# Two causal attentions on 64-key blocks with two heads on the partitions

## The diff under test

The scores of both layers are held with 64 keys on the partitions twice over: a pair of heads h2 = 0, 1 takes partitions 0 to 63 and 64 to 127. A pair has 256 + 192 + 128 + 64 = 640 columns (two heads had 768), and a batch element is five units of 1,024 columns. Each head's queries and keys stand on 48 rows of its half of the partitions, and a pair's scores are two products, one on each half. In layer 1 the ranks use buffer psS[0] and the scores psS[1]; the table of the queries is added to the ranks by TensorE in two bfloat16 parts, the maxima of a unit are one VectorE reduction, and the negated maxima are stored by a transfer into three more rows of the queries (the keys have ones there). Three units of five get their key table from VectorE, two from TensorE. Queries and keys have three buffers in place of two, and values four, written in padded form by ScalarE. The key and query tables are loaded in their final order, so the products with flip go, and GpSimd splits them into parts during layer 0. All steps are unrolled, and both scatters of tokens are issued in the last step. The moments and the normalisation of a step are made one step earlier.

```diff
...
+BLK = 64
+NB = T // BLK
+PAIRS = H // 2
 VW = 32
+UNITS = 5
+QKB, VB = 3, 4
...
+PAIR_BLOCKS = ((0, 0), (1, T), (3, 2 * T - BLK))
+RANK_BLOCKS = ((3, 0), (2, T), (0, 2 * T - BLK))
+TOTAL = 2 * B
...
+        key_table = tables[:, 0:TW].rearrange("p (a c) -> p a c", a=PAIRS)
+        key_parts = tables[:, TW:TW + 3 * TW // 2].bitcast(BF16).rearrange("p (k a c) -> p k a c", k=3, a=PAIRS)
+        query_parts = tables[:, 5 * TW // 2:7 * TW // 2].bitcast(BF16).rearrange("p (k a c) -> p k a c", k=2, a=PAIRS)
+        query_table = tables[:, 7 * TW // 2:9 * TW // 2].rearrange("p (a c) -> p a c", a=PAIRS)
...
+        qs = [sb(f"qs{u}", [P, PAIRS, T], BF16) for u in range(QKB)]
+        ks = [sb(f"ks{u}", [P, PAIRS, T], BF16) for u in range(QKB)]
+        vals = [sb(f"vals{u}", [P, NB, PAIRS, VW]) for u in range(VB)]
+        ones_pad = sb("ones_pad", [P, 2, VW])
...
+        probs = [wide_all[:, i * 1024:(i + 1) * 1024] for i in range(UNITS)]
...
-            body(base, True, False)
-            with engine.Fori(base + 1, base + NS - 2) as s:
-                body(s, False, False)
-            body(base + NS - 2, False, False)
-            body(base + NS - 1, False, True)
+        def steps(body, base=0):
+            for s in range(base, base + NS):
+                body(s, s == base, s == base + NS - 1)
...
+            def load(n):
+                if n >= QKB:
+                    sp.wait_ge(scored, UNITS * (n - QKB + 1))
...
+                        for h2 in range(2):
+                            at = BLK * h2 + row
+                            sp.dma_start(to[n % QKB][at:at + rows, :, :].rearrange("r a t -> r (a t)"),
+                                         bass.AP(tensor=scr.tensor,
+                                                 offset=scr.offset + (3 * (n % 4) + which[0]) * P * T + h2 * BLK * T,
+                                                 ap=[[PAIRS * T, DK], [step_of_parts, len(which)], [1, PAIRS * T]]))\
+                              .then_inc(qk_in[n % QKB], 16)
...
+            def load_maxima(m):
+                sp.wait_ge(negT_done, m + 1)
+                for h2 in range(2):
+                    at = BLK * h2 + HROWS
+                    to = qs[(m + B) % QKB][at:at + 3, :, :].rearrange("k a t -> k (a t)")
+                    sp.dma_start(to, mT[:, BLK * h2:BLK * (h2 + 1)]).then_inc(m_in, 16)
...
             def body(s, first, last):
+                if s + 1 < NS:
+                    keep(s + 1)
+                    spread(s + 1)
+                    load(2 * s + 2)
+                    fill_slots(s + 1)
+                    load(2 * s + 3)
+            steps(body)
...
             def body1(s, first, last):
+                n = 2 * s
+                if not last:
+                    keep(s + 1)
                     spread(s + 1)
+                    load(n + 2)
+                load_maxima(n + 1 - B)
+                if not last:
+                    load(n + 3)
+                    load_maxima(n + 2 - B)
+            steps(body1, NS)
...
+                    scatter0(0, NT)
...
-                    scatter1(0, EARLY1)
-                if not first:
-                    pad(s, 1, 8 * s)
-                    gates(s, 1, 2 * s)
...
+                    scatter1(0, NT)
+            steps(body1, NS)
...
-            scatter1(EARLY1, NT)
...
+            def clip(n, i):
+                dve.wait_ge(exp_done, UNITS * n + i + 1)
+                if i == 4:
+                    to = probs[i].rearrange("p (a c) -> p a c", a=8)
+                    top = bass.AP(tensor=cap[:].tensor, offset=cap[:].offset, ap=[[2 * T, P], [0, 8], [1, P]])
+                else:
+                    to = probs[i].rearrange("p (a c) -> p a c", a=2)
+                    top = bass.AP(tensor=cap[:].tensor, offset=cap[:].offset, ap=[[2 * T, P], [0, 2], [1, 2 * T]])
+                dve.scalar_tensor_tensor(out=to, in0=to, scalar=CLIP_LO, in1=top, op0=ALU.max, op1=ALU.min).then_inc(clipped, 1)
...
+            def add_bias(n, i):
+                if i not in ADDED:
+                    return
+                dve.wait_ge(scored, UNITS * n + i + 1)
+                dve.wait_ge(weighed, weighed_by(n - 1, i))
...
+                else:
+                    to = probs[i].rearrange("p (w c) -> p w c", w=2)
+                    for b, at in PAIR_BLOCKS:
+                        width = T - BLK * b
+                        p0 = pair_of(i, 0)
+                        last = dve.tensor_tensor(to[:, :, at:at + width], psS[1][:, :, at:at + width],
+                                                 key_table[:, p0:p0 + 3:2, 0:width], ALU.add)
+                last.then_inc(biased, 1)
...
+            def maxima(m, i):
+                dve.wait_ge(ranked, UNITS * m + i + 1)
+                dve.tensor_reduce(out=granules[:, 16 * i:16 * (i + 1)], in_=psS[0][:].rearrange("p a (g c) -> p (a g) c", c=BLK),
+                                  axis=AX.X, op=ALU.max).then_inc(maxed, 1)
+            def negate(m):
+                dve.wait_ge(maxed, UNITS * (m + 1))
...
+                dve.wait_ge(combined, 4 * (m + 1))
...
+                    ranks = not (last and u)
+                    m = n + u + 1 - B
+                    if ranks:
+                        maxima(m, 0)
+                    add_bias(n + u, 0)
+                    if ranks:
+                        maxima(m, 1)
+                    add_bias(n + u, 1)
+                    if not (first and u == 0):
+                        if last and u == 0:
+                            slots1()
+                        finish(1 - u, n + u - 1)
+                        add_out(n + u - 1)
+                    if u and s + 2 < 2 * NS:
+                        stream(s + 2 - NS)
+                        moments_of(s + 2)
+                    if ranks:
+                        maxima(m, 2)
+                    add_bias(n + u, 2)
+                    if u == 0 and not last:
+                        split(s + 1)
+                    if u and s + 2 < 2 * NS:
+                        normalise(s + 2)
+                    if ranks:
+                        maxima(m, 3)
+                    add_bias(n + u, 3)
+                    if ranks:
+                        maxima(m, 4)
+                        negate(m)
+                    add_bias(n + u, 4)
+                    if u and routes_now(s):
+                        choose()
+                    if u and last:
+                        blocks_and_weights()
+            steps(body1, NS)
...
+            def exps1(n, i):
+                if i in ADDED:
+                    act.wait_ge(biased, added_by(n, i))
+                    act.activation(probs[i], probs[i], ACT.Exp).then_inc(exp_done, 1)
+                else:
+                    act.wait_ge(scored, UNITS * n + i + 1)
+                    act.wait_ge(weighed, weighed_by(n - 1, i))
+                    act.activation(probs[i].rearrange("p (a c) -> p a c", a=2), psS[1][:], ACT.Exp).then_inc(exp_done, 1)
...
+            def score_unit(n, i, ps, rows, done):
+                qb, kb = qs[n % QKB], ks[n % QKB]
+                cells = []
+                if i < 4:
+                    for b, at in PAIR_BLOCKS:
+                        cells += [(w, pair_of(i, w), b, at) for w in range(2)]
+                else:
+                    cells += [(p % 2, p, 2, p // 2 * P) for p in range(PAIRS)]
+                begun = set()
+                for w, p, b, at in cells:
+                    width = T - BLK * b
+                    for h2 in range(2):
+                        r = BLK * h2
+                        last = pe.matmul(ps[r:r + BLK, w, at:at + width], kb[r:r + rows, p, BLK * b:BLK * (b + 1)],
+                                         qb[r:r + rows, p, BLK * b:T], start=(w not in begun), stop=True, skip_group_check=True)
+                    begun.add(w)
+                if done is not None:
+                    last.then_inc(done, 1)
+            def score(n, i):
+                c = UNITS * n + i
+                if i == 0:
+                    pe.wait_ge(qk_in[n % QKB], 192 * (n // QKB + 1))
+                if c >= 2:
+                    pe.wait_ge(exp_done, c - 1)
+                score_unit(n, i, psS[c % 2], HROWS, scored)
...
+                if k < 2:
+                    cells = [(b, at, [(k + 2 * g, 2 * k + g // 2, g % 2) for g in range(4)]) for b, at in PAIR_BLOCKS]
+                else:
+                    cells = [(2, None, [(2 * g + j, 4, j) for g in range(4)]) for j in range(2)]
+                for b, at, group in cells:
+                    width = T - BLK * b
+                    for part in range(2):
+                        to = part * T + BLK * b
+                        for g, (p, i, w) in enumerate(group):
+                            from_ = w * 2 * T + (p // 2 * P if at is None else at)
+                            stationary = vals[n % VB][:, b, p, :] if part == 0 else ones_pad[:, p % 2, :]
```

(179 more changed lines are left out.)

890 lines of the change are left out of this document (343 added, 547 removed).

## What the kernel has to compute

```python
# layer 0
scores = jnp.einsum('bhtd,bhsd->bhts', q, k) * SCALE
scores = jnp.clip(scores, -10.0, 10.0) + causal_mask
attn = jax.nn.softmax(scores, axis=-1)
out = jnp.einsum('bhts,bhsd->bhtd', attn, v)      # then Wout

# layer 1: only keys at 38 distances (0..32, 48, 64, 96, 128, 192) count
scores = jnp.einsum('bhnd,bhond->bhno', q, K_all) * scale + pos_bias.T[None, :, None, :]
scores = jnp.where(invalid, -jnp.inf, scores)
alpha = jax.nn.softmax(scores, axis=-1)
out = jnp.einsum('bhno,bhond->bhnd', alpha, V_all)
gate = jax.nn.sigmoid(x @ Wgate.T + bgate)
attn_out = flat(out) * gate @ Wout.T + bout
```

## Baseline

| quantity | value |
|---|---|
| time, median of 3 | 1155.18 us (1154.0 to 1162.87) |
| the profiled execution: time, span | 1156.15 us, 1154.2 us |
| PE busy | 866.6 us (75%) |
| VectorE (DVE) busy | 667.9 us (58%) |
| ScalarE (ACT) busy | 368.6 us (32%) |
| GpSimd (POOL) busy | 333.2 us (29%) |
| granted TensorE clock, mean | 0.887 |

### One profiled run, no edit

The page is one execution under the profiler, slowest core; times in us unless marked ns, Lnnn a source line. Parts: engine busy times, 40 slices in busy tenths (PEclk is TensorE's granted clock), DMA queues, the critical chain, the costliest instruction groups (busy, mean ns, idle before and its releaser), DMA issues.

```text
span 1154.2 us, 25310 instructions
## 1 busy us (share of the span) xinstructions
PE 866.6 (75%) x8874; PEld 614.4 (53%) x8874; DVE 667.9 (58%) x2325; ACT 368.6 (32%) x691; POOL 333.2 (29%) x357
## 2 busy tenths in 40 slices
PE   3877786776724478787878888886873899999990
PEld 2444454444514156565655665654651788887650
DVE  5676767768713368787878777878660122222342
ACT  2434444343401123333333333332330333333330
POOL 5221221212683211202030303031775000000775
PEclk9888879888867679998999899988996999999995
DMA  7644223442334402130312121231212566665332
GB/s 232 174 124 121 74 72 103 123 124 69 88 100 115 109 11 82 30 90 24 88 38 80 42 67 57 52 59 31 77 62 71 156 192 188 197 186 152 106 98 69
DMA packets 127647, 113.46 MB, mean 98 GB/s; under 512 B 10941, under 2 KB 111114, under 8 KB 124522
## 3 DMA queue, kind: packets, MB, share of 16 engines
q1 hardware_dynamic: 121322, 99.91, 30.6%
q0 software_dynamic: 6272, 12.86, 4.1%
HBM read 70.70 MB, written 37.83 MB: 94 GB/s over the span
## 4 chain that ended last, share of the span: by engine, by line
issue 40%; POOL 17%; PE 17%; DVE 11%; DMA 8%; SPq 5%; ACT 1%; POOLq 0%; DVEq 0%; ACTq 0%
POOL tables L643 5%; POOL x_slots L614 4%; DMA tables<-in_L_ffn_w 4%; PE psN L1738 4%; POOL x_slots L544 3%; PE psN L1401 2%; DVE psS L905 2%; PE psS L1728 2%; POOL rstd L485 1%; PE psS L1565 1%; SPq L396 1%; POOL k_parts L498 1%; DMA ks<-scr_k 1%; PE psA L1348 1%; DVE xn L680 1%
## 5 line engine op out<-in xcount | busy, mean ns | idle before, releaser
L1189 ACT ACTIVATE wide_all<-psS 128x768 f32<-128x768 f32 x128 | 96.9, 809 | 107.2 <-PE psS L1382 106.9
L1401 PE MATMUL psN<-wide_all,ones_pad 128*32 128x256 f32 (+1 forms) x2048 | 121.4, 360 | 0.0
L1401 PE MATMUL psN<-wide_all,vpad 128*32 128x256 f32 (+1 forms) x2048 | 119.5, 355 | 0.2
L643 POOL DMA_INDIRECT tables<-y_slots,slots_at x64 | 61.7, 963 | 198.4 <-DMA y_slots<-tables 179.2
L905 DVE CUSTOM_DVE_ANT_0 psS<-psS,tables 128x256 f32<-128x256 f32 x256 | 118.3, 462 | 0.0
L699 DVE SCALAR_TENSOR_TENSOR wide_all<-wide_all,diagcap 128x1024 f32<-128x1024 f32 x64 | 78.4, 1225 | 64.0 <-ACT wide_all L1189 63.9
L1562 PE MATMUL psS<-qs,ks 96*128 96x128 bf16 (+1 forms) x512 | 108.0, 257 | 8.7 <-DVE smax L905 7.3
L903 DVE CUSTOM_DVE_ANT_0 psS<-psS,tables 128x128 f32<-128x128 f32 x256 | 82.0, 320 | 55.7 <-issue 55.6
L1275 ACT ACTIVATE wide_all<-psS 128x384 f32<-128x384 f32 x128 | 61.3, 490 | 160.6 <-PE psS L1551 160.3
L1565 PE MATMUL psS<-tables,flip 128*128 128x128 bf16 (+1 forms) x768 | 105.7, 256 | 0.0
L1324 ACT ACTIVATE wide_all<-psS,tables 128x256 f32<-128x256 f32 x160 | 62.8, 474 | 127.7 <-PE psS L1728 77.1
(11 more groups left out here) (265 smaller groups left out, 1682.4 us busy)
## 6 DMA issues: line engine op xcount, KB each, us to landing
tables<-in_L_ffn_w SPq DMA_DIRECT2D x80, 256.0 KB, 3.0
scr_q<-q_parts SPq DMA_DIRECT2D x32, 192.0 KB, 2.3
scr_k<-k_parts SPq DMA_DIRECT2D x32, 192.0 KB, 2.3
qs<-scr_q SPq DMA_DIRECT2D x32, 192.0 KB
ks<-scr_k SPq DMA_DIRECT2D x32, 192.0 KB
x_slots<-ones_sq SPq DMA_DIRECT2D x8, 640.0 KB, 6.7
tables<-x_slots SPq DMA_DIRECT2D x40, 128.0 KB, 2.3
y_slots<-tables SPq DMA_DIRECT2D x40, 128.0 KB, 3.0
```

Source lines behind the costliest of these rows:

```text
L643: pool.indirect_dma_start(picked[:, t, k, :], None, y_slots, bass.IndirectOffsetOnAxis(ap=slots_at[:, k, t:t + 1], axis=0))\
L1189: act.activation(probs[q][:, 2 * half:2 * half + 2, :], psS[half][:, :, 0:QW], ACT.Exp, scale=SCALE).then_inc(exp_done, 1)
L1401: last = pe.matmul(psN[u][VW * g:VW * (g + 1), at + to[0]:at + to[1]], w, probs[q][:, g, cols[0]:cols[1]], start=(q == 0 and part == 0 and ...
```

## Measured

Change in run time: +8.9%.

The changed kernel takes 1260.86 us (1258.68 to 1262.17) against 1157.65 us measured beside it: 1.0886 times, 95% interval 1.0835 to 1.0936. It is slower by 103 us, where 1035 us was forecast. Its profiled execution has a span of 1259.5 us.

A forecast was written before the change was run, and what follows sets the result against it. The prediction took TensorE to bound layer 1's steps once VectorE is relieved. It summed 1155 - 42 (layer 1) - 30 (scatter) - 45 (layer 0) - 8 (set-up) + 5 (start of layer 1) = 1035 us, range 985 to 1085.

The forecast's parts named there:

- A step of layer 1 from 56 to 50 us: Second layer's attention: a step of two batch elements falls from about 56 to 50 us, some 42 us over seven steps.
- so TensorE becomes the bound: Layer 1 step: with VectorE relieved, TensorE sets the time, its work hardly shrinking; a step takes 50 us.
- VectorE's part: Layer 1 step: reductions replace 64 max instructions, so VectorE falls from about 50 to 35 us.
- The two heads of a pair: Score products: they double in number and cost the same only if a pair's two heads overlap.
- The strongest way to slower: Paired products do not overlap, units wait for single buffers: layer 1 step 66 us, kernel about 1190 us; slower 0.07.
- Thirty microseconds from the scatter of layer 1: Scatter behind layer 1: 64 issues of 0.97 us need 62 us where 82 passed, and start earlier; another 30 us saved.
- Layer 0, from 35 to 29 or 30 us a step: First layer: prefetching and a sixth fewer columns cut a step of some 35 us; 45 us less over eight steps.
- prefetching a step ahead: Layer 0: with a sixth fewer columns, it should bring a step to 29 to 30 us, as key transfers leave TensorE gaps.
- Set-up 8 us shorter: Set-up before the layers: it loses the reversed tables, about 8 us.
- the start of layer 1: Start of the second layer: it gains about 5 us of waiting, added to the forecast time.

## Review

### Why the prediction was wrong

The forecast was 1035 us; the kernel took 1261, so not only the size but the direction was wrong. The largest part, and the main cause, is an order on VectorE: in layer 1, the reciprocal of the denominators and the two products around it, which end a batch element, were moved from ahead of the next element's table additions to behind two maxima and two of these additions. TensorE's output product stands in its stream behind the second unit's scores and waited for them 4.6 us, twice a step, with 6.8 us at a clock of 0.58 behind a wait. With only these operations put ahead again, at the head of the next element's work, the kernel took 1207.8 us beside 1154.1, 53.7 us over in place of the changed kernel's 103.2, so this order is worth 49.5 us of the 103.2, give or take some 8 by the two intervals.

- *A step of layer 1 from 56 to 50 us.* The forecast was that VectorE is relieved, "so TensorE becomes the bound". A step took 64.9 us. VectorE's part was right: 43.8 us busy a step before, 34.8 after, 9 less (15 were forecast, from a sum of groups that overlap). The failed step is "so TensorE becomes the bound", and with it a step read off busy sums. TensorE's work did stay the same (46.7 us at clock 0.97 before, 51.3 at 0.87 after: by estimate 45 us at full clock in both), but the time was set by which operation stood in front of which. The diff showed the moved operations and the sum passed over them.
- *The step without that wait.* With the end of a batch element put first, a step took 56.2 us, no better than before, so the 9 us taken from VectorE bought nothing there. The two engines wait for each other: TensorE 5.8 us a step for maxima, VectorE 16.1 us at the reciprocal for weighed values, with its maxima behind that and one buffer for the ranks (the scores from which the maxima are taken). Leaving out the query-table products there, about a quarter of TensorE's work at full clock, left the time at 1206 us. Which of the waits sets the 56 us, the order or the single buffer, was not isolated.
- *The two heads of a pair.* The prediction left open whether their products overlap. They do: twelve of them, 1,024 columns on each half of the partitions, take 0.57 us from the first to the next group (605.34 to 605.91), and the twelve query-table products behind them, as many columns one after the other, 0.98 (to 606.89). The strongest way to slower was forecast with a step of 66 us, from products that do not overlap and from single buffers. That it lies near the measured 64.9 is luck: the products overlap, and the wait for maxima was 2.4 us a step where that for the heads was 9.2.
- *Thirty microseconds from the scatter of layer 1.* None came. Its 82 us before had been read as 62 of issues with 20 of waiting. The 64 issues took 80 us in the changed kernel as well, 0.97 us each with 0.30 between: the rate was the limit. The slots also came later, from step 7 in place of step 6; with the choice of experts and the slots alone moved back to step 6, the kernel took 1249.2 us, by which that is worth 8, at the edge of the noise.
- *Layer 0, from 35 to 29 or 30 us a step.* It went from 36.0 to 34.2 (six steps from the projection at 54.5 us to that at 270.2 before, five from 115.6 to 286.4 after). The failed step is "prefetching a step ahead": a third buffer is there, but the loads for step s + 1 still follow the projection made within step s. In the chain of waits a step is split, GpSimd's subtraction (2.1 us), the store (3.2), twelve issues (7.0; six before), the landing (2.3), and only then scores, so TensorE still waits for keys (45 us over layer 0, 23 before; 18 of the 45 at the start of one step). It waits as long for finished heads (48 us; 38 before), and in the five steps from 136 to 306 us longer: 4.7 us a step for heads, 3.0 for keys (3.6 and 4.1 in five steps before). So the keys are not the only limit. All this is read from traces; issuing half of the loads from ScalarE, meant to show it, lengthened the step to 36.9 us instead (1283.8 us).
- *Set-up 8 us shorter.* The projection that opens layer 1 began at 399.3 us in place of 377.5, 22 later. Each table line is now written to device memory 64 times; that transfer takes up to 28.6 us to land, and the five issues of loads right behind it on SyncE's queue take 25.5 us together, against 2.5 with each line written once. Moving it back in the queue gave nothing (1264 us); writing each line once, with the other two parts undone as well, gave 1183 us, and layer 0's scatter then starts 19.4 us earlier, which is what the copies cost.
- *What is left.* 26 us over the kernel before remain with all three undone (the order on VectorE, the late choice of experts, the copies of the table lines), where a gain was forecast. About 14 of them are the start of layer 1, for which the prediction added 5: from its projection to its first scores it is 31.7 us before, and 45.5 us in that kernel, with five ranks one after another at 4.2 us each and a transfer of the maxima. The rest was not isolated.

### What to carry to other kernels

Before adding up what an engine saves, follow for each product that another engine waits for where its producer stands in the in-order stream; an operation moved behind others of the same engine can cost more than the work taken away. An operation put first that waits for another engine holds back all that stands behind it. A gap between issues that recurs is part of the rate, not waiting, until a trace shows a releaser. A third buffer prefetches nothing while the data for it are made in the same step.

### What the runs showed of the hardware

Work taken from TensorE can come back through its clock: without the query-table products 56 us hold by estimate about 10 us less work at full clock (34.4 and 34.6 us in place of 45.4 and 43.6), and the granted clock is 0.77 and 0.76 in place of 0.94 and 0.88.

Issues on SyncE's queue were slow behind two large transfers with many short rows, the table lines (1,024 rows of 1,276 bytes, 1,276 KB, each). The three loads right behind them took this long to issue in the changed kernel:

```profile
11.55 5.96 SPq L284 DMA_DIRECT2D routes<-in_L_attn_Wqkv  x1
17.56 5.93 SPq L284 DMA_DIRECT2D routes<-in_L_attn_Wout  x1
23.54 4.44 SPq L284 DMA_DIRECT2D routes<-in_L_attn_Wgate  x1
```

With each line written once, 16 rows a transfer, they took 0.42, 0.48 and 0.43 us. Whether the rows or the bytes count was not separated.

A VectorE pass took longer beside a GpSimd pass over a large tile: the clip that has a median of 1.22 us took 4.95 at 195.46 us, beside a GpSimd subtraction over 2,048 columns from 195.24 to 199.32 us. A reciprocal at 193.33 us, beside a GpSimd cast of the same width, took its usual 1.75. No run tested the cause.
